# First attention of a four-layer block: a second score pass with keys on partitions, run by pairs of heads, in place of transposing the probabilities

## The diff under test

The query and key projections lose the doubled heads: two chunks of 128 columns each, where there were four. Their high and low parts go to DRAM and come back as tiles in which each head has 64 partitions: q as high, low, high and k as high, high, low, 16 rows each, so that one product gives all three terms; two heads (a pair) stand on the two halves of the partitions. Scores are formed twice. The first pass has queries on partitions, is masked by an identity product with a bf16 mask as before, and gives the row maxima alone, two pairs ahead. The negated maxima are transposed, copied to SBUF and sent by a DMA into a 49th row of the q tile, beside a row of ones in k. The second pass has keys on partitions and contains the subtraction of the maximum; ScalarE forms the exponentials straight into the layout that the product with the values reads. GpSimd zeroes the upper triangle of the diagonal blocks. The products with the values are spread over the next two pairs. The projections of the next sequence follow the attention of this one, and VectorE's part of the gates moves from the first attention to the second (L679). The loop over the sequences is written out. The old unit loops on TensorE, ScalarE and VectorE (L761 to L777, L400 to L413, L565 to L586) and the additions into `alone` on GpSimd (L366) are removed; the diff is cut to the lines that replace them.

```diff
+            def spread(b):
+                sp.wait_ge(hi_ready, 4 * b + 4)
+                sp.wait_ge(lo_ready, 4 * b + 4)
+                for part in range(4):
+                    sp.dma_start(dram["qk"][part].rearrange("(c p) t -> p c t", p=P), raw[:, part].bitcast(F32)).then_inc(split_stored, 16)
+                sp.wait_ge(split_stored, 64 * b + 64)
+                if b:
+                    sp.wait_ge(st_ps, b * STEPS)
+                for tile, parts in ((q4, (0, 1, 0)), (k4, (2, 2, 3))):
+                    for slot, part in enumerate(parts):
+                        for i in range(2):
+                            rows = slice(64 * i + HD * slot, 64 * i + HD * (slot + 1))
+                            src = dram["qk"][part].rearrange("(r i d) t -> i d r t", i=2, d=HD)[i]
+                            sp.dma_start(tile[rows].bitcast(F32), src).then_inc(heads_loaded, 16)
...
+                sp.dma_start(xbeta[:], dram["x"][b].rearrange("(t p) d -> p t d", p=P)).then_inc(res_loaded, 16)
+                for pair in range(PAIRS):
+                    sp.wait_ge(nm_ready, b * PAIRS + pair + 1)
+                    for i in range(2):
+                        sp.dma_start(q4[64 * i + QROW:64 * i + QROW + 1, pair, :].bitcast(F32),
+                                     mrow[NT * i:NT * (i + 1), pair % 4, :].bitcast(F32)).then_inc(m_loaded, 16)
+                if b < B - 1:
+                    spread(b + 1)
...
+                for pair in range(PAIRS):
+                    for s in range(2, PSTEPS):
+                        blk, i = divmod(s, 2)
+                        pool.wait_ge(exp_ready, b * STEPS + pair * PSTEPS + s + 1)
...
+                        g.affine_select(out=diagonal, in_=diagonal, compare_op=ALU.is_ge, fill=0.0, base=0,
+                                        pattern=[[0, 2], [1, P]], channel_multiplier=-1).then_inc(sel_ready, 1)
...
+                    a.activation(mrow[:, pair % 4, :], ps[0:MAXIMA, NMB, 0:P], ACT.Copy).then_inc(nm_ready, 1)
...
+                for pair in range(1 - LEAD, PAIRS):
+                    if pair + 1 < PAIRS:
+                        negated(pair + 1)
+                    if pair < 0:
+                        continue
...
+                    for s in range(PSTEPS):
+                        blk, i = divmod(s, 2)
+                        u = b * STEPS + pair * PSTEPS + s
+                        act.wait_ge(st_ps, u + 1)
+                        first, n = ((0, T), (0, T - P), (P, T - P))[blk]
+                        to = (OFF[0], OFF[1], OFF[3])[blk]
+                        a.activation(pT[:, (2 * pair + i) % SLOTS, to:to + n], ps[:, STB[u % len(STB)], first:first + n],
+                                     ACT.Exp).then_inc(exp_ready, 1)
...
+                    dve.wait_ge(mx_ps, count + 1)
+                    column = i * NT + qt
+                    v.tensor_reduce(out=nmx[:, pair % 2, column:column + 1], in_=ps[:, MXB[count % len(MXB)], 0:width],
+                                    axis=AX.X, op=ALU.max, negate=True).then_inc(max_ready, 1)
...
+                    if b and w < GATE_PARTS - len(POOL_PARTS):
+                        gates(dve, b - 1, [part for part in range(GATE_PARTS) if part not in POOL_PARTS][w])
...
+                for w, first, done in ((wq, 2, q_ps), (wk, 4, k_ps)):
+                    for c in range(DK):
+                        for k in range(DK):
+                            last = mm(ps[:, first + c, :], w[:, k, c * P:(c + 1) * P], tT[0][:, k, :],
+                                      start=(k == 0), stop=(k == DK - 1))
+                        last.then_inc(done, 1)
...
+                def row_max(pair, qt):
+                    first = b * UNITS + pair * MAXIMA + 2 * qt
+                    if first >= 2:
+                        pe.wait_ge(max_ready, first - 1)
+                    width = max(qt + 1, 2) * P
+                    for i in range(2):
+                        rows = slice(64 * i, 64 * i + QROW)
+                        mm(ps[:, MXB[(first + i) % len(MXB)], 0:width], q4[rows, pair, qt * P:(qt + 1) * P], k4[rows, pair, 0:width],
+                           start=True, stop=False)
+                    for i in range(2):
+                        mm(ps[:, MXB[(first + i) % len(MXB)], qt * P:(qt + 1) * P], identb[:], cmask[:],
+                           start=False, stop=True).then_inc(mx_ps, 1)
+                def turn_maxima(pair):
+                    count = b * PAIRS + pair
+                    pe.wait_ge(max_ready, (count + 1) * MAXIMA)
+                    if count:
+                        pe.wait_ge(nm_ready, count)
+                    nc.tensor.transpose(ps[0:MAXIMA, NMB, 0:P], nmx[:, pair % 2, :], ident[:]).then_inc(nm_ps, 1)
+                def scores(pair, blk):
+                    for i in range(2):
+                        u = b * STEPS + pair * PSTEPS + 2 * blk + i
+                        if u >= len(STB):
+                            pe.wait_ge(exp_ready, u - len(STB) + 1)
+                        rows = slice(64 * i, 64 * i + QROW + 1)
+                        bank = ps[:, STB[u % len(STB)], :]
+                        if blk < 2:
+                            last = mm(bank[:, 0:T - blk * P], k4[rows, pair, blk * P:(blk + 1) * P], q4[rows, pair, blk * P:T],
+                                      start=True, stop=True)
+                        else:
+                            mm(bank[:, 0:2 * P], k4[rows, pair, 3 * P:T], q4[rows, pair, 2 * P:T], start=True, stop=True)
+                            last = mm(bank[:, 2 * P:T], k4[rows, pair, 2 * P:3 * P], q4[rows, pair, 2 * P:T], start=True, stop=True)
...
+                    for j in range(HG):
+                        last = mm(ps[j * HP:(j + 1) * HP, OTB, kt * P:T], vaug[:, kt, G * HG + j, :],
+                                  pT[:, (G * HG + j) % SLOTS, OFF[kt]:OFF[kt] + T - kt * P],
+                                  start=(kt == 0), stop=(kt == NT - 1), skip_group_check=True)
...
+                pe.wait_ge(heads_loaded, LOADED * (b + 1))
+                pe.wait_ge(v_ready, 2 * (b + 1))
+                for pair in range(-LEAD, PAIRS):
+                    if pair >= 0:
+                        pe.wait_ge(m_loaded, 32 * (b * PAIRS + pair + 1))
+                    for quarter in range(NT):
+                        if pair + LEAD < PAIRS:
+                            row_max(pair + LEAD, quarter)
+                        if quarter == 0 and 0 <= pair + 1 < PAIRS:
+                            turn_maxima(pair + 1)
+                        if pair >= 0 and quarter < 3:
+                            scores(pair, quarter)
+                        if pair >= 2 and 1 <= quarter <= 2:
+                            weighted(pair // 2 - 1, pair % 2 * 2 + quarter - 1)
+                for kt in range(NT):
+                    weighted(NG - 1, kt)
...
+            projections(0)
+            for b in range(B):
+                attention(b)
+                if b < B - 1:
+                    projections(b + 1)
```

More of the change, by code:

```diff
@@ L34 @@
 FFN_SCALE = FP ** -0.5
-UNITS = H * NT
 TINY = 1e-30
-LAG = 3
-ACT_QT, DVE_QT = (0, 1, 2), (3,)
-SLOTS = 6
+PAIRS = H // 2
+QROW = 3 * HD
+MAXIMA = 2 * NT
+UNITS = PAIRS * MAXIMA
+PSTEPS = 2 * 3
+STEPS = PAIRS * PSTEPS
+LEAD = 2
+LOADED = 12 * 16
+OFF = (0, T, 2 * T, 2 * T - P)
+PW = 2 * T + 2 * P
+SLOTS = 2 * HG
 HOLD1 = 3
-HOLD = 2
 def layer0_and_layer1_attention(nc, dram, kept):
@@ L71, in layer0_and_layer1_attention @@
         beta = sb("beta", [P, D])
-        wt = sb("wt", [P, DK, D])
+        (wt,), (ss, nrm, est, m12, rden) = in_turn(
+            [("wt", [P, DK, D], F32)], [(n, [P, NT * (H + KV)], F32) for n in ("ss", "nrm", "est")] +
+            [("m12", [P, 4, NT * 2 * FH], F32), ("rden", [P, NT, H], F32)])
         tern = sb("tern", [P, DK, D])
@@ new lines, in next_x @@
+            def next_x(b):
+                sp.wait_ge(first_ps, 2 * b)
+                sp.dma_start(x_in[:], dram["x"][b].rearrange("(t p) d -> p t d", p=P)).then_inc(x_loaded, 16)
+            spread(0)
+            next_x(1)
+            for b in range(B):
+                if b:
+                    sp.wait_ge(rope_ready, b)
+                    sp.wait_ge(v1_ready, b * NT)
+                sp.dma_start(xbeta[:], dram["x"][b].rearrange("(t p) d -> p t d", p=P)).then_inc(res_loaded, 16)
[6 more added lines that the diff above has]
+                    spread(b + 1)
+                if b < B - 2:
+                    next_x(b + 2)
@@ L227, in store @@
[L227 to L235, removed]
+                sp.dma_start(dram["xs"][b], xhl[:].rearrange("p a k t -> p (a k t)").bitcast(F32)).then_inc(store_sem, 16)
+            sp.wait_ge(store_sem, B * 32)
@@ L330, in _ @@
             pool.wait_ge(const_g, 3)
-            with pool.Fori(0, B) as b:
+            for b in range(B):
                 step = [0]
@@ L348, in root @@
                     g.tensor_tensor(out=rstd[:], in0=ve[:], in1=mhalf[:, 0:NT], op=ALU.pow).then_inc(rstd_ready, 1)
```

(165 more changed lines are left out.)

227 lines of the change are left out of this document (100 added, 127 removed).

## The program it belongs to

```python
q = split_heads(x @ Wq + bq)
k = split_heads(x @ Wk + bk)
v = split_heads(x @ Wv + bv)
att = jnp.einsum('bhtd,bhsd->bhts', q, k) * (1.0 / math.sqrt(Dh))
att = jnp.where(causal[None, None], att, -jnp.inf)
att = jax.nn.softmax(att, axis=-1)
o = jnp.einsum('bhts,bhsd->bhtd', att, v)
...
x = _layernorm(x + attention(x))       # layer 0, attention: the change is here
x = _layernorm(x + ternary(x))         # one product with a quantised weight
x = _layernorm(x + window_attention(x))  # layer 1: 16 query heads, 4 key heads, window of 128
x = _layernorm(x + routed_heads(x))    # 8 heads, 2 of 8 experts each; gates from x
```

## Baseline

| | before |
|---|---|
| median of three runs | 3675.51 us |
| the profiled execution's time | 3678.5 us |
| its span in the profile | 3676.7 us |
| mean granted TensorE clock | 0.944 of full speed |
| PE busy | 3279.1 us (89%), 17650 instructions |
| DVE busy | 2841.5 us (77%), 7072 instructions |
| ACT busy | 1608.4 us (44%), 3725 instructions |
| POOL busy | 1407.7 us (38%), 1721 instructions |

### Its profile

The page is one execution under the profiler, slowest core; times in us unless marked ns, Lnnn a source line. Parts: engine busy times, 40 slices in busy tenths (PEclk is TensorE's granted clock), DMA queues, the critical chain, the costliest instruction groups (busy, mean ns, idle before and its releaser), DMA issues. The chain is left out here.

```text
span 3676.7 us, 64884 instructions
## 1 busy us (share of the span) xinstructions
PE 3279.1 (89%) x17650; PEld 2562.2 (70%) x17650; DVE 2841.5 (77%) x7072; ACT 1608.4 (44%) x3725; POOL 1407.7 (38%) x1721
## 2 busy tenths in 40 slices
PE   7787878787878787599999999999999999999996
PEld 4454545555545554488888888888888888888885
DVE  6666666666666666588888888888888888888887
ACT  4343444443444444344444444444444444444444
POOL 3030302020212121155555555555555555554555
PEclk9898989897989898799999999999999999999998
DMA  1000000000000000210110100100100101001001
GB/s 48 1 24 1 24 1 24 1 24 1 24 1 24 1 19 1 96 65 27 56 35 34 60 34 29 54 34 34 61 34 33 50 34 60 34 34 60 23 34 69
DMA packets 26052, 120.08 MB, mean 33 GB/s; under 512 B 3088, under 2 KB 12176, under 8 KB 15248
## 3 DMA queue, kind: packets, MB, share of 16 engines
q1 hardware_dynamic: 25872, 117.92, 8.7%
HBM read 101.13 MB, written 16.78 MB: 32 GB/s over the span
## 5 line engine op out<-in xcount | busy, mean ns | idle before, releaser
L1309 PE MATMUL psB<-whl,cT 128*128 128x512 f32 x3120 | 775.8, 397 | 1.9 <-DVE cT L1256 0.9
L1309 PE MATMUL psB<-whl,xhlB 128*128 128x512 f32 x3072 | 745.3, 391 | 1.3 <-DVE part L1188 1.2
L1309 PEld LDWEIGHTS psB<-whl,cT 128*128 128x128 f32 x3120 | 579.4, 188 | 139.8 <-DVE vacc L1192 4.4
L1309 PEld LDWEIGHTS psB<-whl,xhlB 128*128 128x128 f32 x3072 | 574.3, 188 | 132.3 <-DVE part L1188 7.5
L1120 ACT ACTIVATE weighted<-psB,go 128x256 f32<-128x256 f32 x1040 | 430.6, 469 | 375.9 <-PE psB L1309 370.7
L1074 POOL TENSOR_TENSOR total<-weighted 128x256 f32<-128x256 f32 x260 | 192.0, 739 | 849.8 <-ACT weighted L1120 821.3
L1192 DVE SCALAR_TENSOR_TENSOR vacc<-psB,gs,vacc 128x128 f32<-128x128 f32 x1536 | 435.6, 343 | 41.6 <-PE psB L1309 41.2
L1074 POOL TENSOR_TENSOR total<-total,weighted 128x256 f32<-128x256 f32 x520 | 402.3, 774 | 69.9 <-ACT weighted L1120 38.6
L347 POOL TENSOR_TENSOR ve<-mv,eps 128x4 f32<-128x4 f32 x32 | 8.3, 259 | 906.9 <-DVE mv L524 906.9
L404 ACT ACTIVATE probs<-psA,nmax 128x128 f32<-128x128 f32 (+3 forms) x512 | 274.0, 535 | 165.5 <-DVE nmax L573 161.7
L762 PE MATMUL psA<-kT,alone 128*128 128x256 f32 (+2 forms) x1024 | 288.5, 373 | 7.4 <-DVE vaug L561 7.4
(11 more groups left out here) (178 smaller groups left out, 5906.6 us busy)
## 6 DMA issues: line engine op xcount, KB each, us to landing
xhlB<-routed_input SPq DMA_DIRECT2D x65, 1024.0 KB, 4.8
stage<-in_wf SPq DMA_DIRECT2D x8, 2304.0 KB, 9.4
routed_input<-xhl SPq DMA_DIRECT2D x8, 1024.0 KB, 4.4
x_in<-in_x SPq DMA_DIRECT2D x8, 512.0 KB, 3.6
routed_residual<-x SPq DMA_DIRECT2D x8, 512.0 KB, 4.5
acc<-routed_residual SPq DMA_DIRECT2D x8, 512.0 KB, 12.3
out<-acc SPq DMA_DIRECT2D x8, 512.0 KB, 2.9
stage<-in_wf SPq DMA_DIRECT2D x2, 1024.0 KB, 8.0
```

What stands on the lines that cost most here:

```text
L1309: last = mm(out, stationary(s), moving(m), start=(k == 0), stop=(k == n - 1))
```

## Timing with the edit

Change in run time: +3.5%.

The kernel after takes 3803.48 us (median of three runs, 3801.8 to 3805.76), against 3675.51 us before. The ratio is 1.0346, with a 95% interval of 1.0329 to 1.0364: about 128 us slower. The profiled execution has a span of 3800.1 us. TensorE's mean granted clock fell from 0.944 to 0.867; PE is busy 3297.0 us, DVE 2682.0, ACT 1454.9 and POOL 1354.3.

What follows compares the result with a forecast made beforehand. TensorE was taken to set the pace in the loop over the sequences. 15 us saved a sequence, less gates and first-sequence wait: 3675 - 120 + 32 + 18 = 3605 us, between 3525 and 3690 eight times in ten.

Steps and rivals of the forecast that it cites:

- What bounds: In the loop over eight sequences TensorE sets the pace: busy 55.77 us in 60 us of the units, 465 instructions.
- The step that failed: First attention: 41 TensorE instructions a pair of heads in place of 60, 328 a sequence, 42 us at the old pace.
- The maxima of the first two pairs: Start of the attention: nothing hides these maxima; eight VectorE reductions are about 3.9 us a pair, so 4 us added.
- the drain: End of a sequence's first attention: 4 us estimated, after the eight pairs.
- the slower case: First attention: chain takes 8 us a pair, not 6; TensorE waits, clock falls, attention 75 us, about 3705 us; slower 0.14.
- the bubbles of 8 us a sequence: Before each pair's second pass, maxima are reduced, transposed, copied and sent: a 1 us bubble in each of eight pairs.
- The projections: Start of a sequence: half of the projections removed, 7.1 of about 14.2 us, judged by the q part alone.
- the start of a sequence: The part beside the attention: 15 to 17 us, with the attention's 58 us giving 74 us in place of 89.
- The gates: About 10 us of VectorE work moves to the 31 us second attention; charged 4 us a sequence, 32 us.
- The first sequence: It waits for its heads to travel through DRAM with nothing beside it: about 18 us.

## Afterwards

### Why the prediction was wrong

The prediction was 3605 us, faster; the kernel became slower, 3803.48 us. The main cause is TensorE's granted clock in the first attention: it fell from 0.98, nearly always 2.4 GHz, to 0.50, which is 1.2 GHz, and stayed there in all eight sequences through the 55 us in which the row maxima are formed, although PE was busy 48.29 of 55.30 us in them. With the products of both score passes over all 128 partitions in place of 48 or 49, with the instructions and columns of the kernel after, the clock came back to 0.87, the stage from the gate logits to the next q projection fell from 83.7 to 67.6 us, and the kernel took 3674.01 us: 129 us given back, as much as the whole slowdown. Of the other 69 us between the forecast and the time, about 63 are found in smaller terms, told below: 4 us a sequence in the attention, 14 us in the gates and 15 us in the first sequence.

- What bounds: the prediction took TensorE as the bound of the first attention. That held: PE was busy 61.67 of 68.80 us in it before and 48.29 of 55.30 us after.
- The step that failed: TensorE's work was counted as 328 instructions at the old pace of 0.129 us, 42 us for a sequence. (That is 60 us over 465 instructions, the pace of the window; the 55.77 us of busy time named beside it would give 0.120.) The count was right; the pace belonged to a clock of 0.97, and that the new stage would keep this clock was assumed without a reason. At half the clock the products with the values took 1060 ns each, where the same instructions took 605 with the score products over all 128 partitions and the clock at 0.87. The attention was forecast at 58 us and took 77, from its first score product to its last product with the values. With the clock at 0.87 it was 62.
- The maxima of the first two pairs: 4 us were added for them, though eight reductions, those of one pair, had been put at 3.9 us. From the first score product to the first product of the second pass it took 12.1 us, and 13.3 with the clock at 0.87. There the eight pairs and the drain took 49 us where 42 + 8 + 4 were forecast, so that the sum of 58 came near 62 in part because two misses offset each other.
- The other side: the slower case named the granted clock, but made it follow from a chain of maximum, transpose, copy and DMA of 8 us a pair. With the chain taken away the clock was still 0.50 and the kernel at 3771.24 us, so the chain cost 32 us, less than the bubbles of 8 us a sequence in the forecast, and was not the cause of the clock. TensorE waited 7.7 us for reductions in an attention and never visibly for the DMA. This case was also added up wrongly: an attention of 75 us in place of 58 is 136 us more over eight sequences, 3741 us and not 3705.
- The projections: halved as forecast (7.13 to 3.70 us for q). From the q projection to the output projection it is 16.0 us, within the 15 to 17 forecast for the start of a sequence.
- The gates: charged with 4 us a sequence for their move into the second attention; that stage grew from 43.7 to 52.1 us, 8.4 us. The work itself was sized well, about 10 us on VectorE against 9.4 us measured (busy 38.30 us in place of 28.91), but only about 1 us of it was hidden. Put back on top of the products over 128 partitions they saved 46 us in all (3628.06 against 3674.01 us), where 32 were charged. GpSimd's five steps of the gates moved with VectorE's, and its product by ranks, on which VectorE waits there, takes 2.21 us in place of 1.29.
- The first sequence: charged with 18 us for the heads' way through DRAM, which came from no row. TensorE stood still for 31.86 us until they had landed. The first gate logits came 45.6 us later, and 33 us later with the score products over all 128 partitions (238.6 against 205.8 us). Twelve loads of 256 KB moved at about 130 GB/s with nothing beside them.

With the score products over all 128 partitions and the gates back in the first attention the kernel took 3628.06 us, 47 us below the kernel before. That kernel adds up the scores of two heads and does not subtract the maximum; it is no finished version, and no run shows a complete kernel of this form that is faster than the one before.

The Trainium skill, on the page "TensorE: Matmul & The Clock Gate", in its Part 3 on packing small matmuls, says that products on different row groups run at the same time in the array. The trace agrees: in the kernel after 14 products of 48 x 512, of 791 ns each, keep TensorE busy for 5.6 us, half of their sum. The closing table of the same page of the Trainium skill advises such slicing for products with a contraction under 128. In this kernel the measurement decides the other way: side by side at a clock of 0.50 the stage took 83.7 us, in series over all partitions at 0.87 it took 67.6.

What is not settled is which property of the products the clock followed. Among the runs it was 0.50 with 48 and 49 rows, 0.60 to 0.70 with 64, and 0.87 with 128; the last of these also ended the side-by-side form, and no run held that apart. Nor did a run hold apart what else may end with that form, such as a cost of going back and forth between products on half of the rows and on all of them. That the clock counts by itself is shown with the form kept: with the score products over 64 rows, side by side throughout, the same instructions took 51.4 us at a clock of 0.60 and 47.4 at 0.70.

### What to carry to other kernels

A sum of instructions at the old pace holds only while the granted clock does, so when a change puts products on fewer rows of the array, ask for the clock of the new stage as a term of its own, and price the stage at 1.2 GHz as the slow case. A busy PE says nothing on it: read the clock column of the windows beside the busy column, and compare an instruction that the change did not touch. A stage with products side by side on the halves of the array can take longer than the same stage with them in series on all rows: here two products took 0.80 us side by side at a clock of 0.50 and 0.79 us in series at 0.87, and TensorE's other work ran faster.

### What the runs showed of the hardware

- TensorE's granted clock stood at 0.50 for 55 us at a stretch while its records showed it busy 87% of the time.
- Within one kernel, with the score products over 64 partitions, sequences with the same instructions settled at two clocks, 0.60 and 0.70, and at two times, 51.4 and 47.4 us.
- GpSimd's product of a 128 x 512 tile by the ranks took 2210 ns in the second attention after the change and 1288 ns in the first before it; beside it in the second VectorE multiplies two SBUF operands. The Trainium skill, on the page "SBUF — State Buffer", in "Who interferes with whom", says that a VectorE instruction with two SBUF inputs contends with a GpSimd instruction that reads SBUF. The two numbers agree with it. So do two neighbouring steps of the second attention below: GpSimd's sum of two such tiles beside VectorE's multiplication took 2.18 us, and its product of two, with VectorE idle, 1.26 us; the same sum took 1.27 us with the gates back in the first attention.

```profile
L288 POOL TENSOR_TENSOR gw<-gw,rank x4: 2207/2210/2213, 610.7 to 822.0; 128x512 f32<-128x512 f32 x4
```

```profile
625.44 2.18 POOL L326 TENSOR_TENSOR gw<-gw 128x512 f32<-128x512 f32 x1 [2.53 <-DVE gw L283]
627.69 1.26 POOL L328 TENSOR_TENSOR gw<-gw 128x512 f32<-128x512 f32 x1
```

```profile
625.27 1.22 DVE L720 TENSOR_TENSOR pT<-pT,keep 128x1024 f32<-128x1024 f32 x1
629.39 0.20 DVE L332 TENSOR_SCALAR m<-m 128x64 f32<-128x64 f32 x1 [2.90 <-POOL m L330]
```

- ScalarE's exponential of 128 x 384 took 600 ns before the change, with an operand of one bias a partition, and 489 ns after it, without; the tile it writes differs too.
- The loads of the first heads, which fill 16 partitions each, landed after 8.3 us (q) and 17.8 us (k) in the median when queued together, at about 130 GB/s:

```profile
q<-split_heads SPq DMA_DIRECT2D x6, 256.0 KB, 8.3
k<-split_heads SPq DMA_DIRECT2D x6, 256.0 KB, 17.8
```
